# A transformer layer on 8 cores: one projection of the last supertile moved into the tail, and the last norms' factors moved from GpSimd to ScalarE

## The edit

One of the tiles of supertile 14 (its second, rows of tile T - 3) keeps its final projection out of the loop over supertile 15. Its two groups of 8 matmuls run in the tail: the first after the projection of tile T - 2, the second after the transposes of tile T - 1. Their results go to PSUM banks `ybank[2]` and `ybank[3]`, VectorE adds them between the two `scaled` pairs, and its store stands after that of tile T - 2. The residual of the last supertile is read into another slot (`side`), and the transposed tile T - 2 gets a buffer of its own. The factors 1/sqrt(var + eps) of the last two `g2` norms are computed on ScalarE with Ln and Exp, in place of GpSimd's add and pow; one Exp without use stands ahead of them. The factors of the norms behind them (`x_rstd`) stay on GpSimd.

```diff
--- before.py
+++ after.py
@@ -118,7 +118,7 @@
 
         hL = [VB(b + 512 * k, 256) for b in (W + 45056, W + 51200, W + 57344) for k in range(8)]
         nbL = [nb, b2b]
-        nTL = [nT, chunks(VB(W + 24576, D))]
+        nTL = [chunks(VB(W + 28672, D)), chunks(VB(W + 24576, D))]
 
         o = W + 61440
         identb = VB(o, P)
@@ -211,6 +211,8 @@
             return slot[2 * (j % 3) + sub]
 
         def side(j):
+            if j == NSUP - 1:
+                return slot[2 * ((j + 1) % 3) + 1]
             return slot[2 * ((j + 2) % 3) + 1]
 
         def ring(j, k):
@@ -1221,7 +1223,8 @@
                 if i + 1 < NSUP:
                     x1_turn(sy, i + 1, 0)
                 o_store(sy, i - 1, 0)
-                o_store(sy, i - 1, 1)
+                if i + 1 < NSUP:
+                    o_store(sy, i - 1, 1)
                 if i + 1 < NSUP:
                     x1_turn(sy, i + 1, 1)
             if i + 2 < NSUP:
@@ -1229,8 +1232,10 @@
                     sy.wait_ge(s_out[0], 16 * i)
                 x_in(sy, i + 2, 0)
                 sy.wait_ge(b_qh, 4 * (i + 2))
+            elif i + 1 < NSUP:
+                sy.wait_ge(s_out[1], 16 * i)
             else:
-                sy.wait_ge(s_out[1], 16 * i)
+                sy.wait_ge(s_out[1], 16 * (i - 1))
             xb_in(sy, i, 0)
 
         def pool_b(gp, i):
@@ -1365,7 +1370,7 @@
                 t_add(v, i + 1, 1, 1, sbank[1])
                 t_stats(v, i + 1, 1)
                 x1(v, i + 1, 1)
-            if post:
+            if post and pre:
                 o_add(v, i - 1, 1, 0, sbank[0])
                 o_add(v, i - 1, 1, 1, sbank[1])
             if far:
@@ -1448,17 +1453,11 @@
                     else:
                         te.wait_ge(b_t, 4 * (i + 1) + 2)
                     attn(te, i + 1, 1, 1, sbank[1])
-                if c == 16 and post:
-                    if pre:
-                        te.wait_ge(b_t, 4 * (i + 1) + 3)
-                    else:
-                        te.wait_ge(b_o, 4 * (i - 1) + 1)
+                if c == 16 and post and pre:
+                    te.wait_ge(b_t, 4 * (i + 1) + 3)
                     final(te, i - 1, 1, 0, sbank[0])
-                if c == 17 and post:
-                    if pre:
-                        te.wait_ge(b_t, 4 * (i + 1) + 4)
-                    else:
-                        te.wait_ge(b_o, 4 * (i - 1) + 2)
+                if c == 17 and post and pre:
+                    te.wait_ge(b_t, 4 * (i + 1) + 4)
                     final(te, i - 1, 1, 1, sbank[1])
                 if c == 19 and not post:
                     te.wait_ge(b_t, 4 * (i + 1) + 3)
@@ -1490,12 +1489,19 @@
                     den(te, i + 2, 3, sbank[1], b_den)
 
 
+
+
         eF = [[psH[:, 0:512], psH[:, 512:1024]], [ybank[0], ybank[1]]]
 
         def sync_e(sy):
             sy.wait_ge(b_xa, 2 * LAST + 1)
             xb_in(sy, LAST, 1)
-            o_store(sy, LAST, 0)
+            sy.wait_ge(b_o, 4 * LAST)
+            sy.dma_start(out_d[(T - 2) * P:(T - 1) * P, :], home(LAST, 0)[:, :]
+                         ).then_inc(s_out[0], 16)
+            sy.wait_ge(b_o, 4 * LAST + 2)
+            sy.dma_start(out_d[(T - 3) * P:(T - 2) * P, :], home(LAST - 1, 1)[:, :]
+                         ).then_inc(s_out[1], 16)
             sy.wait_ge(b_o, 4 * LAST + 3)
             sy.dma_start(out_d[(T - 1) * P:T * P, 0:HALF], home(LAST, 1)[:, 0:HALF]
                          ).then_inc(s_out[1], 16)
@@ -1505,15 +1511,24 @@
 
         def pool_e(gp):
             for sub in range(2):
-                u_rstd(gp, LAST, sub)
                 x_rstd(gp, LAST, sub)
 
         def act_e(sc):
+            def rstd(sub):
+                n = 2 * LAST + sub + 1
+                sc.wait_ge(b_mvu, n)
+                sc.activation(ru[sub][:, :], mvu[sub][:, 1:2], AF.Ln, bias=EPS_LN).then_inc(b_eu, 1)
+                sc.wait_ge(b_eu, n)
+                sc.activation(ru[sub][:, :], ru[sub][:, :], AF.Exp, scale=-0.5).then_inc(b_ru, 1)
+
+            sc.wait_ge(b_x1, 2 * LAST + 1)
+            sc.activation(rt[0][:, :], ec[:, :], AF.Exp)
+            rstd(0)
             for sub in range(2):
+                if sub == 1:
+                    rstd(1)
                 for nh in range(2):
                     sc.wait_ge(e_tn, 2 * sub + nh + 1)
-                    if nh == 0:
-                        sc.wait_ge(b_wf, 4 * LAST)
                     sc.activation(nTL[sub][:, 4 * nh:4 * nh + 4, :],
                                   sbf[nh][:, 0:HALF].rearrange("p (c s) -> p c s", c=4),
                                   AF.Copy).then_inc(e_nT, 1)
@@ -1545,7 +1560,7 @@
             def scaled(sub):
                 for nh in range(2):
                     half = home(LAST, sub)[:, nh * HALF:(nh + 1) * HALF]
-                    v.wait_ge(b_wf, 4 * LAST + 2 * sub + nh + 1)
+                    v.wait_ge(b_wf, 4 * LAST - 2 + 4 * sub + nh + 1)
                     if nh == 0:
                         v.wait_ge(b_rx, 2 * LAST + sub + 1)
                     v.scalar_tensor_tensor(half, eF[sub][nh], rx[sub][:, 0:1], half, ALU.mult,
@@ -1556,31 +1571,28 @@
                 u_gain(v, LAST, sub)
                 xa(v, LAST, sub)
                 centre(sub)
-            for sub in range(2):
-                scaled(sub)
+            scaled(0)
+            for nh in range(2):
+                half = home(LAST - 1, 1)[:, nh * HALF:(nh + 1) * HALF]
+                v.wait_ge(b_wf, 4 * LAST + nh + 1)
+                v.tensor_tensor(half, ybank[2 + nh], half, ALU.add).then_inc(b_o, 1)
+            scaled(1)
 
         def pe_e(te):
-            y_step(te, NFCH * NSUP - 1)
-            for k in (2, 3):
-                for c in range(EARLY, NFCH):
-                    ii = te.matmul(ybank[k], hL[c - EARLY][:, P:2 * P],
-                                   w2_v[c][:, (k % 2) * HALF:(k % 2 + 1) * HALF], start=False,
-                                   stop=(c == NFCH - 1))
-                ii.then_inc(b_yd, 1)
-            for sub in range(2):
+            def turn(sub):
                 for nh in range(2):
                     te.wait_ge(e_cen, 2 * sub + nh + 1)
                     if sub == 1:
                         te.wait_ge(e_nT, nh + 1)
-                    elif nh == 0:
-                        te.wait_ge(b_o, 4 * LAST)
+                    else:
+                        te.wait_ge(b_o, 4 * LAST - 2)
                     for c in range(4):
                         ii = te.transpose(sbf[nh][:, c * P:(c + 1) * P],
                                           nbL[sub][:, nh * HALF + c * P:nh * HALF + (c + 1) * P],
                                           identb[:, :])
                     ii.then_inc(e_tn, 1)
-                if sub == 1:
-                    te.wait_ge(b_u, 4 * LAST + 2)
+
+            def last(sub):
                 for nc4 in range(2):
                     te.wait_ge(e_nT, 2 * sub + nc4 + 1)
                     for nh in range(2):
@@ -1590,6 +1602,23 @@
                                            start=(c == 0), stop=(c == NCH - 1))
                         if nc4 == 1:
                             ii.then_inc(b_wf, 1)
+
+            y_step(te, NFCH * NSUP - 1)
+            for k in (2, 3):
+                for c in range(EARLY, NFCH):
+                    ii = te.matmul(ybank[k], hL[c - EARLY][:, P:2 * P],
+                                   w2_v[c][:, (k % 2) * HALF:(k % 2 + 1) * HALF], start=False,
+                                   stop=(c == NFCH - 1))
+                ii.then_inc(b_yd, 1)
+            turn(0)
+            last(0)
+            te.wait_ge(b_u, 4 * LAST + 3)
+            final(te, LAST - 1, 1, 0, ybank[2])
+            turn(1)
+            te.wait_ge(b_u, 4 * LAST + 4)
+            final(te, LAST - 1, 1, 1, ybank[3])
+            last(1)
+
 
         with nc.Block("main", no_gpsimd_drain=True) as blk:
             @blk.sync
```

## The program it belongs to

```python
def _L0_attn_ref(src, ...):            # src = layernorm(x)
    Q, K = elu(src @ Wq + bq) + 1, elu(src @ Wk + bk) + 1
    KV = einsum('bshd,bshm->bhdm', K, src @ Wv + bv)
    Z = 1 / (einsum('bshd,bhd->bsh', Q, K.sum(axis=1)) + EPS)
    o = einsum('bshd,bhdm,bsh->bshm', Q, KV, Z)
    t = layer_norm(src + o @ Wo + bo, g1, be1)
    y = gelu(t @ W1 + b1) @ W2 + b2
    return layer_norm(t + y, g2, be2)

x = x + _L0_attn_ref(layernorm(x), ...)
x = x + layernorm(x) @ Wf.T + pooled(layernorm(x)) @ disha     # "final"; one matrix WfT in the kernel
```

## The kernel as it stood

| what | value |
|---|---|
| time, median of 3 runs | 1537.61 us (lowest 1536.17) |
| profiled execution, its own time | 1535.11 us |
| span of its slowest core (core 5) | 1533.6 us; cores 1524.6 to 1533.6 |
| TensorE matmul busy | 1494.8 us, 97% |
| VectorE / ScalarE / GpSimd busy | 978.7 (64%) / 515.7 (34%) / 418.3 us (27%) |
| mean granted TensorE clock by core | 0.994 to 0.999 |
| chain that ended last | PE 78%, DMA 12%, DVE 6%, issue 2% |

### One profiled run, no edit

The page is one execution under the profiler, slowest core; times in us unless marked ns, Lnnn a source line. Parts: engine busy times, 40 slices in busy tenths (PEclk is TensorE's granted clock), DMA queues, the critical chain, the costliest instruction groups (busy, mean ns, idle before and its releaser), DMA issues.

```text
span 1533.6 us, 26643 instructions; the slowest of 8 cores (1524.6 to 1533.6 us)
## 1 busy us (share of the span) xinstructions
PE 1494.8 (97%) x9240; PEld 888.8 (58%) x9240; DVE 978.7 (64%) x1084; ACT 515.7 (34%) x921; POOL 418.3 (27%) x404
## 2 busy tenths in 40 slices
PE   5999999998999999999999999999999999999997
PEld 2444444444556666666666666666666666666663
DVE  4676666666767657675857566576758576665334
ACT  2444444445532323232323323232323333232221
POOL 3323232332464222312222222223122222222101
PEclk9999999999999999999999999999999999999998
DMA  9969999989752212213131223222131312121121
GB/s 201 209 167 202 195 197 171 207 171 240 138 134 75 78 55 83 76 49 90 49 90 54 78 49 79 53 84 76 50 90 49 96 49 77 49 80 52 56 69 41
DMA packets 141024, 157.52 MB, mean 103 GB/s; under 512 B 94688, under 2 KB 102880, under 8 KB 140896
## 3 DMA queue, kind: packets, MB, share of 16 engines
q1 hardware_dynamic: 119568, 123.06, 28.1%
q0 software_dynamic: 14112, 25.70, 12.3%
q10 hardware_dynamic: 7216, 7.08, 1.4%
HBM read 117.53 MB, written 41.94 MB: 104 GB/s over the span
## 4 chain that ended last, share of the span: by engine, by line
PE 78%; DMA 12%; DVE 6%; issue 2%; POOL 1%; ACT 1%; SPq 0%; DVEq 0%; ACTq 0%; POOLq 0%
PE psH L1408 27%; PE psY L1386 26%; DMA arena<-x 8%; PE psS L901 7%; PE psS L718 6%; PE psY L619 5%; PE psS L590 3%; DMA arena<-Wv 2%; DVE arena L509 1%; DMA arena<-WfT 1%; DMA qt_s<-arena 1%; DVE arena L829 1%; PE psS L808 1%; DVE arena L488 1%; DVE arena L489 1%
## 5 line engine op out<-in xcount | busy, mean ns | idle before, releaser
L1408 PE MATMUL psH<-arena 128*128 128x256 bf16 x4096 | 530.6, 273 | 1.0 <-DVE arena L1108 1.0
L1386 PE MATMUL psY<-arena 128*128 128x512 bf16 x2000 | 515.6, 379 | 2.2 <-ACT arena L1308 1.7
L1308 ACT ACTIVATE arena<-psH,arena 128x256 bf16<-128x256 f32 x512 | 243.6, 476 | 753.9 <-PE psH L1408 752.0
L1408 PEld LDWEIGHTS psH<-arena 128*128 128x128 bf16 x4096 | 400.7, 98 | 143.1 <-issue 1.2
L1386 PEld LDWEIGHTS psY<-arena 128*128 128x128 bf16 x2000 | 195.5, 98 | 130.2 <-issue 3.7
L829 DVE RECIPROCAL arena<-arena 128x512 f32<-128x512 f32 x60 | 200.8, 3346 | 59.8 <-ACT arena L819 59.8
L619 PE MATMUL psY<-arena 128*128 128x512 bf16 x944 | 213.9, 380 | 0.7 <-DVE arena L520 0.7
L619 PEld LDWEIGHTS psY<-arena 128*128 128x128 bf16 x944 | 91.2, 98 | 105.8 <-issue 3.6
L770 POOL TENSOR_TENSOR arena<-arena 128x1024 f32<-128x1024 f32 x32 | 68.4, 2141 | 230.6 <-ACT arena L765 116.9
L713 POOL TENSOR_TENSOR arena<-arena 128x1024 f32<-128x1024 f32 x32 | 68.6, 2144 | 211.1 <-ACT arena L708 208.0
L335 POOL TENSOR_TENSOR arena<-arena 128x1024 f32<-128x1024 f32 x29 | 67.6, 2332 | 203.3 <-DVE arena L526 202.8
(11 more groups left out here) (133 smaller groups left out, 1333.9 us busy)
## 6 DMA issues: line engine op xcount, KB each, us to landing
arena<-x SPq DMA_DIRECT2D x64, 512.0 KB, 5.7
xb_s<-arena SPq DMA_DIRECT2D x32, 512.0 KB, 6.5
arena<-W POOLq DMA_DIRECT2D x64, 256.0 KB, 7.5
arena<-xb_s SPq DMA_DIRECT2D x32, 512.0 KB, 3.2
out<-arena SPq DMA_DIRECT2D x31, 512.0 KB, 3.0
arena<-qt_s SPq DMA_DIRECT2D x16, 512.0 KB, 3.2
qt_s<-arena ACTq DMA_DIRECT2D x26, 256.0 KB, 9.1
arena<-WfT SPq DMA_DIRECT2D x16, 256.0 KB, 2.8
```

The costliest lines, as they stand in the source:

```text
L1308: sc.activation(h_buf(n)[:, :], hbank[n % 2], AF.Gelu, bias=b1c[:, c:c + 1]).then_inc(b_g, 1)
L1386: ii = te.matmul(ybank[k], h_buf(n)[:, (k // 2) * P:(k // 2 + 1) * P], w2_v[c][:, (k % 2) * HALF:(k % 2 + 1) * HALF], start=(c == 0), stop ...
L1408: ii = te.matmul(hbank[n % 2], w1_v[c // NCH][:, w, (c % NCH) * P:(c % NCH + 1) * P], x1T[i % 2][:, w, :], start=(w == 0), stop=(w == NCH ...
```

## Measured

The edit hardly moved the run time (-0.36%).

The kernel with the change took 1529.95 us (median of 17 runs), the kernel before 1535.54 us (median of the 17 runs that now stand beside them; the 1537.61 us above was the median of the first three). The ratio is 0.9964, 95% interval 0.9955 to 0.9972: 5.5 us faster (6.9 to 4.3). A few runs with a disturbed die are left out of the ratio.

A forecast was written before the change was run, and what follows sets the result against it. TensorE was taken to bound the kernel until the last GELU; 3.5 + 1.3 + 2.6 - 0.9 = 6.5 us saved gave 1531.1 us, 8 times in 10 between 1528.8 and 1534.8.

The forecast's parts named there:

- Loop: Loop over the last supertile: the held tile's two projections, 1.73 us each on gapless TensorE, leave it, saving 3.46 us.
- Factors on ScalarE: Tail: VectorE's 0.97 us wait for GpSimd's factor shrinks by about 0.9 us per tile, 1.3 us together.
- The first tile's share: Tail: only some 0.4 us of this tile's factor saving counts, as an add must wait for 48 matmuls.
- Clock: Last 16 matmuls: with TensorE's wait half filled, they run at 2.4 GHz, 3.46 us against 6.12, giving 2.6 us.
- Second held group in front of the last matmuls: Tail, after the last transposes: 1.73 us less a 0.5 us wait and what faster transposes give, costing 0.9 us.
- VectorE's two extra adds: Tail: these adds, 0.69 us each, lie in VectorE's wait for the last matmuls.
- The stores: End of kernel: the extra one is issued some 3 us ahead of the last; queueing 1 to 2 us was the feared case.
- that the clock would stay up: Tail: with about 0.7 us of TensorE's wait left idle, the clock was expected to stay at 2.4 GHz.
- The way to no gain that was named: Tail: clock falls, second held projection costs 3 us, last stores queue 1 to 2 us; 1537.3 us, no separate chance given.

## Review

### Why the prediction was right, and which terms were off

The main cause of the 5.5 us: TensorE was full until the last GELU and had an open wait in the tail, and one tile's final projection went from the one to the other. The loop over the last supertile fell from 51.99 to 48.54 us on every core, 3.45 us, the length of the two groups moved. The rest, 1.69 us in the mean of the cores, comes from the tail: 1.73 us because its last matmuls now run at the full 2.4 GHz and 1.04 us from the factors on ScalarE, less 1.07 us for the held matmuls that stand in front of the last ones. By terms, against the forecast of 6.5 us:

- **Loop, forecast 3.5, measured 3.45.** Two groups of 8 matmuls at 1.73 us, taken from an engine without gaps. This was right, and it is the largest term.
- **Factors on ScalarE, forecast 1.3, measured 1.04** (the last tile is centred 18.27 us after the last GELU, before 19.31). VectorE's wait for the factor fell from 0.97 to 0.24 us per tile, so 0.73, not 0.9: ScalarE had the factor ready at 1507.29 us and VectorE's gain pass ended at 1508.09, yet the next pass began 0.24 us after that end. Before, those 0.24 us lay inside the 0.97. The first tile's share was capped by the last matmuls of W2, as forecast (0.4): VectorE's add that waits for them came 0.3 us earlier relative to the last GELU. ScalarE's table load for Exp took 1.28 us right behind the last GELU, and 2.46 us of idle time were left before the factor was wanted. The Trainium skill, ScalarE: Activation LUTs (What ACT_TABLE_LOAD costs), gives about 1283 ns for it; the trace agrees.
- **Clock, forecast 2.6, in the mean 1.73.** The mechanism was right and the size too large for the chip's time, because the step took the 6.12 us of the last 16 matmuls from core 5, where they were slowest of all. Core 0 had them in 4.79 us in the same execution, and the eight tails before were 26.96 to 28.49 us long. On core 5 itself the forecast size fits: 28.49 us against 25.81 once 13 useless matmuls fill the wait (told below). But the chip's time followed the mean: over all executions that entered the ratios, the slowest core's span lay 3.9 and 4.3 us above the mean of the eight before (27 and 16 executions) and 4.0 us above it with the change (13), so equal tails did not bring the slowest core nearer to the rest. The kernel before, with 13 matmuls whose result nobody reads put into the wait and nothing else changed, measures the term by itself: tails 25.80 us against a mean of 27.53, so 1.73 us, a mean span 1.6 us shorter, and a ratio of 0.9984 (0.9972 to 0.9996).
- **Second held group in front of the last matmuls, forecast a loss of 0.9, measured 1.07.** From the start of the last transposes to the start of the last 16 matmuls it is 2.35 us with the change on seven cores, and 1.28 us in the kernel before (19.01 to 21.36 and 20.05 to 21.33 us after the last GELU). VectorE's two extra adds lay in its wait, as forecast: they ended at 1524.69, and it then waited 1.97 us for TensorE.
- **Sum: 3.45 + 1.04 + 1.73 - 1.07 = 5.15 us**, against 5.14 from loop and tail. The stores did not show: from VectorE's last add to the end of the span it is 2.5 us (1530.7 - 1528.2) on the slowest core, 2.6 before (1533.6 - 1531.0).

The time forecast, 1531.1 us, is 1.2 us above the measured 1529.95, although the gain was forecast too large, not too small. That is an accident of the base: the forecast started from the median of the first three executions before (1537.6), and the median of 17 is 1535.54. From that base the forecast 6.5 us would have given 1529.0. The gain itself, 5.5 us (6.9 to 4.3), does not exclude 6.5; that it is nearer to 5 rests on loop and tail of the profiled cores (5.14) and on the mean span of the 8 cores (4.7 us shorter with the change).

One step was assumed and not worked out: that the clock would stay up. The prediction had about 0.7 us of TensorE's wait left idle (3.74 less 1.73 for one held group, less 1.3 for the factors; 1.04 were measured), and no row that it names says how short a wait has to be. The trace before had one that bears on it (core 5: 0.67 us idle, then 16 matmuls of the same shape in 3.61 us), but none for a wait between that and 3.74 us; in so far its coming true at 1.04 us was luck. It also did not say that the clock hangs on both halves of the change. One held group alone, which fills half of the wait, is not enough: with the held projection alone 2.07 us stayed open, the clock fell on five of eight cores, and the tail was 27.87 us in the mean, longer than before the change; with 8 useless matmuls in the kernel before, 2.05 us stayed open and seven of eight cores were slowed in the profiled execution (the ratio over all was 0.9995, 0.9985 to 1.0005). Only together with ScalarE's factors, which bring the last tile 1.04 us nearer, is the wait down to 1.04 us and the clock full on all eight. That it is the filled wait and not ScalarE was shown by the held projection with GpSimd's factors and five useless matmuls behind its first group: 1.00 us open, no core slowed, 26.88 us. So the two halves of the change help each other: alone they shorten loop and tail by 3.1 us (3.45 less the tail's 0.34) and 1.2 us, together by 5.1 us. Whether the length of the open wait or the work ahead of it counts was not separated.

The way to no gain that was named, the clock falling all the same and the second held group slow behind it, is what the held projection alone did on five cores. It cost them 1.4 to 1.7 us of tail against the other three (28.3 to 28.6 us against 26.9), and the loop's 3.45 us outweighed it (ratio 0.9977, 0.9965 to 0.9989).

The Trainium skill, TensorE: Matmul & The Clock Gate (What's actually happening), says that the clock is gated by recent activity, and that the check runs free of the kernel's start, so that the point of change varies. The traces fit: at waits of 2.05 to 2.07 us the same kernel slowed some cores and not others (granted clock 0.76 and 1.00).

### What to carry to other kernels

Work that must be done anyway is worth most in an open wait of the engine that is full elsewhere; count its price twice, by what leaves the full stretch and by what stands in front of the end. Where TensorE's matmuls behind a wait run at the lower clock, look at what of the wait stays open after the change, on every core, and measure; half filled, the wait here still cost the upper clock on 12 of 16 profiled cores. Where the cores' spans differ for other reasons by more than the term is worth, take a clock term as the mean over the cores and not from the slowest one.

### What the runs showed of the hardware

Useless work made the kernel faster: 13 matmuls more in a wait of 3.75 us gave back 1.73 us of tail (ratio 0.9984, 0.9972 to 0.9996). And two changes that each remove a part of a wait gave more together than the sum of what they gave alone, because the clock stayed up only with both: with about 2 us open 12 of 16 cores lost the upper clock (two kernels, one execution each), with 0.95 to 1.04 us none of 24 did (three kernels). What lies between was not run. The lower clock was not tied to the last matmuls: with 2.07 us open it fell, on core 1, on a group of 8 just behind the wait (3.26 us in place of 1.89, granted clock 0.55), and the 16 matmuls after it ran at full pace (3.62 us, clock 1.00).
